# Forty-two rounds of six maxima banks, 118 early pairs, two links of a chain on other engines, and the last projections behind the V products

**Trace summary.** One profiled execution on the slowest core, in us unless ns is written; L12 is line 12 of the kernel. 1 busy time (PEld: TensorE's weight loads), 2 busy tenths in 40 slices (PEclk: granted clock), 3 DMA queues, 4 the chain that ended last, 5 costly groups with the idle time before them and its releaser, 6 DMA issues.

```text
span 861.1 us, 15950 instructions; the slowest of 8 cores (845.8 to 861.1 us)
## 1 busy us (share of the span) xinstructions
PE 821.0 (95%) x6106; PEld 442.5 (51%) x6106; DVE 749.6 (87%) x1206; ACT 670.5 (78%) x1266; POOL 176.4 (20%) x149
## 2 busy tenths in 40 slices
PE   6899998999899999999999999999999999999998
PEld 4798997989885333333333333333333333333224
DVE  4865899899986999999999999999999999999951
ACT  3964544555536898989989889898989999899994
POOL 4741777889852000000000000000000000000000
PEclk9899999999989999999999999999999999999999
DMA  6767992110000003302402310240321000000001
GB/s 175 245 221 219 174 176 67 38 39 3 1 1 2 1 16 57 46 8 44 68 1 35 60 25 13 38 70 1 50 55 14 14 1 14 1 13 10 5 13 49
DMA packets 29828, 44.84 MB, mean 52 GB/s; under 512 B 7924, under 2 KB 20340, under 8 KB 28176
## 3 DMA queue, kind: packets, MB, share of 16 engines
q1 hardware_dynamic: 28376, 43.69, 24.0%
q10 hardware_dynamic: 1376, 0.14, 0.1%
HBM read 27.54 MB, written 11.57 MB: 45 GB/s over the span
## 4 chain that ended last, share of the span: by engine, by line
PE 33%; DVE 33%; issue 1%; ACT 1%; DVEq 0%; ACTq 0%
DVE mx L1331 32%; PE banks L1229 17%; PE banks L1212 8%; PE banks L1197 8%; ACT pr L1317 1%; PE banks L1256 1%; ACT pr L1319 0%; DVE base L1374 0%; DVE nm L134 0%; PE banks L1277 0%; ACT oT L1302 0%; DVE aT L1394 0%; ACT aT L1324 0%; DVE turned L152 0%; PE banks L1283 0%
## 5 line engine op out<-in xcount | busy, mean ns | idle before, releaser
L1331 DVE TENSOR_REDUCE mx<-banks 128x1 f32<-128x512 f32 x800 | 500.0, 682 | 27.7 <-PE banks L1197 26.3
L1317 ACT ACTIVATE pr<-banks 128x512 f32<-128x512 f32 x920 | 475.4, 610 | 53.4 <-PE banks L1212 52.2
L1212 PE MATMUL banks<-qr,kr 64*128 64x512 f32 x1024 | 329.6, 439 | 1.2 <-ACT pr L1317 0.7
L1197 PE MATMUL banks<-kr,qr 62*128 62x512 f32 x800 | 279.3, 439 | 9.8 <-DVE mx L1331 1.5
L1229 PE MATMUL banks<-pr,v 128*32 128x512 f32 x2048 | 272.9, 605 | 0.9 <-ACT oT L1302 0.9
L1212 PEld LDWEIGHTS banks<-qr,kr 64*128 64x128 f32 x1024 | 161.1, 184 | 144.6 <-ACT pr L1317 99.4
L1197 PEld LDWEIGHTS banks<-kr,qr 62*128 62x128 f32 x800 | 129.7, 184 | 153.1 <-ACT pr L1317 93.1
L989 DVE TENSOR_REDUCE mx<-banks 128x2 f32<-128x1024 f32 x112 | 131.7, 1220 | 16.3 <-PE banks L521 16.1
L491 PE MATMUL banks<-xT,experts 64*128 64x512 f32 x768 | 139.2, 402 | 1.0 <-issue 1.0
L491 PEld LDWEIGHTS banks<-xT,experts 64*128 64x128 f32 x768 | 108.0, 192 | 4.4 <-issue 1.2
L503 PE MATMUL banks<-experts,part 64*128 64x256 f32 x768 | 86.2, 285 | 2.9 <-issue 2.9
(11 more groups left out here) (124 smaller groups left out, 431.0 us busy)
## 6 DMA issues: line engine op xcount, KB each, us to landing
kr<-k_parts_d SPq DMA_DIRECT2D x96, 128.0 KB, 5.2
k_parts_d<-part SPq DMA_DIRECT2D x16, 512.0 KB, 4.4
x_place<-in_x SPq DMA_DIRECT2D x8, 512.0 KB, 6.0
qr<-q_parts_d SPq DMA_DIRECT2D x48, 64.0 KB, 2.2
raw<-in_L_ffn_Wg SPq DMA_DIRECT2D x8, 256.0 KB, 7.1
raw<-in_L_ffn_Wu SPq DMA_DIRECT2D x8, 256.0 KB, 5.9
raw<-in_L_ffn_Wd SPq DMA_DIRECT2D x8, 256.0 KB, 6.0
q_parts_d<-part SPq DMA_DIRECT2D x4, 512.0 KB, 4.5
```

What stands on the lines that cost most here:

```text
L1197: nc.tensor.matmul(bank_of("m", n), c.qr[to % SLOTS][r0:r0 + TOP, t * P:(t + 1) * P], c.kr[to % SLOTS][r0:r0 + TOP, b * GT:(b + 1) * GT], ...
L1212: nc.tensor.matmul(bank_of("s", x), c.kr[s % SLOTS][r0:r0 + GROUP, k0:k0 + P], c.qr[s % SLOTS][r0:r0 + GROUP, j * GT:(j + 1) * GT], start= ...
L1317: nc.scalar.activation(pr[:, x % PROBS, :], bank_of("s", x), ACT.Exp).then_inc(st_read, 1)
L1331: nc.vector.reduce_max(c.mx[to % 2][:, grp, t, b:b + 1], bank_of("m", n), AX.X).then_inc(sc_read, 1)
```

**Old kernel.**

| | us |
|---|---|
| measured, median of 3 runs | 865.21 (862.94 to 867.12) |
| the profiled execution's own time | 862.82 |
| its span on the slowest core (core 5) | 861.1 |
| spans of the eight cores | 845.8 to 861.1 |
| PE busy | 821.0 (95%) |
| DVE busy | 749.6 (87%) |
| ACT busy | 670.5 (78%) |
| GpSimd (POOL) busy | 176.4 (20%) |

**Reference program.**

```python
xn = layernorm(x)                              # x: (2, 4096, 256) float32
q, k, v = (heads_of(xn @ W.T + b) for W, b in ((Wq, bq), (Wk, bk), (Wv, bv)))   # 16 heads of 16
probs = softmax((q * 16**-0.5) @ k^T)          # over 4096 keys of the same batch
attn = (probs @ v) @ Wo.T + bo
w = routing_weights(xn, Wr)                    # (tokens, 8 experts)
ffn = sum_e w[e] * ((silu(xn @ Wg[e]) * (xn @ Wu[e])) @ Wd[e])
out = x + attn + ffn
```

**Patch.** Rounds 56 to 111, except the first two of each lap, get a pattern with six maxima in place of seven (42 rounds). Two identical halves of seven bank turns make up that pattern, and the order of heads in the second half is shifted by one so that heads still alternate. The expert stage takes 118 early pairs in place of 112, which leaves 788 banks for attention; the wide rounds begin at round 119 instead of 115, so 77 rounds have the pattern of seven, 42 that of six, and 9 are wide. For the laps whose maxima are complete in the expert stage, the high part is made on ACT and the low part on POOL, one step later, and the turn on DVE at the end of that step. At the end, the projection pieces 0 and 1, which stood before and between the last V products, are moved: piece 0's halves behind each set, piece 1's behind the token sums and the transposes. DVE's addition of piece 1 comes after the last low part.

```diff
+def high_part_on_act(nc, c, lap):
+    nc.scalar.wait_ge(c.max_chain, LINKS * lap + 1)
+    nc.scalar.activation(c.nmp[:, lap % 2, :, 0, :], c.nm[:, :, :], ACT.Identity).then_inc(c.max_chain, 1)
+
+def low_part_on_pool(nc, c, lap):
+    nc.gpsimd.wait_ge(c.max_chain, LINKS * lap + 2)
+    nc.gpsimd.tensor_tensor(c.nmp[:, lap % 2, :, 1, :], c.nm[:, :, :], c.nmp[:, lap % 2, :, 0, :].bitcast(F32), ALU.subtract).then_inc(c.max_chain, 1)
...
-EARLY_PAIRS = 112
+EARLY_PAIRS = 118
...
+        def laps_of(step):
+            return [n // LAP_PAIRS for n in (pair_at(step, place) for place in range(2 * PLACES)) if n is not None and (n + 1) % LAP_PAIRS == 0]
...
             for i in range(STEPS):
+                for lap in laps_of(i - 1):
+                    high_part_on_act(nc, c, lap)
...
                 low_part(i, 1)
+                for lap in laps_of(i - 1):
+                    low_part_on_pool(nc, c, lap)
...
                     if (n + 1) % LAP_PAIRS == 0:
                         dve.wait_ge(pair_read, n + 1)
-                        for step in negate_maxima(nc, c, n // LAP_PAIRS):
-                            step()
+                        negate_maxima(nc, c, n // LAP_PAIRS)[0]()
...
                 pair_maxima(i, 5)
+                for lap in laps_of(i - 1):
+                    negate_maxima(nc, c, lap)[3]()
...
-SEVEN, WIDE = "smmssmsvsmmssmvms", "ssssvssssv"
+SIX, SEVEN, WIDE = "svsmmssmsvsmmssm", "smmssmsvsmmssmvms", "ssssvssssv"
+
+def has_six(r):
+    return 56 <= r < 112 and r % LAP_ROUNDS >= 2
 
 def pattern(r):
-    return SEVEN if r < WIDE_FROM else WIDE
+    return WIDE if r >= WIDE_FROM else SIX if has_six(r) else SEVEN
 
 def maxima_before(r):
-    return min(r * SEVEN.count("m"), LATER_BANKS)
+    return min(sum((SIX if has_six(n) else SEVEN).count("m") for n in range(r)), LATER_BANKS)
...
+        def first_head(r, part):
+            return maxima_before(r) + (part if has_six(r) else 0)
+
         def slot_of(r, i):
             part, rest = divmod(i, SPR // 2)
             odd, turn = divmod(rest, 2)
-            return part, (turn + maxima_before(r)) % 2, odd
+            return part, (turn + first_head(r, part)) % 2, odd
 
         def place(r, part, grp, odd):
-            return part * (SPR // 2) + odd * 2 + (grp + maxima_before(r)) % 2
+            return part * (SPR // 2) + odd * 2 + (grp + first_head(r, part)) % 2
...
+            times_v(SUPERS - 1, ROUNDS - 1, 0)
             pe.wait_ge(early_split, 2)
             project(0, 0)
+            times_v(SUPERS - 1, ROUNDS - 1, 1)
             project(0, 1).then_inc(o_full, 1)
-            times_v(SUPERS - 1, ROUNDS - 1, 0)
-            project_early(1)
-            times_v(SUPERS - 1, ROUNDS - 1, 1)
-            project(1, 1).then_inc(o_full, 1)
...
             last.then_inc(tokens_first, 1)
-            project_early(2)
+            project_early(1)
             pe.wait_ge(divided, 1)
             for t in range(GT // P):
                 last = nc.tensor.transpose(back_bank[:, t * P:(t + 1) * P], quotient[:, t, :], c.ident[:, :])
             last.then_inc(turned_back, 1)
+            project(1, 1).then_inc(o_full, 1)
+            project_early(2)
             project_early(3)
...
-            add_projected(1)
             dve.wait_ge(a_high, 1)
             nc.vector.scalar_tensor_tensor(out=aT[1][last_rows, 1, GT:QN], in0=back_bank[last_rows, :], scalar=c.bv[last_rows, 1:2],
                                            in1=aT[0][last_rows, 1, GT:QN].bitcast(F32), op0=ALU.add, op1=ALU.subtract).then_inc(a_low, 1)
-            add_projected(2)
-            add_projected(3)
+            for i in range(1, OT // 2):
+                add_projected(i)
```

**Estimate beforehand.** DVE was taken to pace attention's rounds of seven and the nine-pair expert steps, ACT the rounds of six. Attention minus 13.1 plus 0.6, expert stage plus 3, end minus 0.6: minus 10.1, so 855.0 us (849.5 to 861.5, 8 in 10).

**Effect.** Faster: a run takes 1.5% less time than it did.

The changed kernel takes 850.88 us (849.88 to 854.26, 4 runs) against 864.78 us before (862.94 to 867.12, 4 runs): a ratio of 0.9845, 95% interval 0.9807 to 0.9882. It is 13.9 us faster by the medians.

The account below looks back on a forecast made before the run.

Parts of the forecast that it names:

- 12.5 us less in attention: Attention stage: 13.1 us less from exchanging rounds of seven and wide rounds for rounds of six, plus 0.6 for the last chain.
- 3 us more in the expert stage: Expert stage: six more pairs, with nine-pair steps bound by DVE, cost plus 3 us, short copies' move included.
- 0.6 less at the end: End: last V products end 1.7 us sooner; moved projections fill most of PE's 0.85 us wait for DVE: minus 0.6.
- The main cause: Expert stage: moving the short copies off DVE was taken to be worth under 1 us alone.
- The rounds of six: Attention: DVE needs 3.73 us, so ACT sets the pace at 4.10 at least; taken as 4.2, 42 rounds cost 176.4 us.
- The last lap's chain: Attention, last lap: chain and eight moves, 5.29 us of them, don't quite fit in the one wide round left: plus 0.6.
- The rival of the prediction: Attention: PE can't refill the ring around V products, rounds of six stay 4.60 us; about 871 us, no separate chance given.

**Why the total was nearly right and its parts were not.**

**What the prediction said.** 10.1 us faster: 12.5 us less in attention, 3 us more in the expert stage for six more pairs with the chain's move included, 0.6 less at the end. Measured: 13.9 us faster by the medians (ratio 0.9845, 0.9807 to 0.9882). Direction and range held, but by luck: by two large errors of opposite sign. In the mean of the eight cores of the two profiled executions attention gave 4.2 us in place of 12.5, the expert stage gave 3.7 where it should have cost 3, and the end gave 1.3 in place of 0.6 (the 1.7 us by which the last sums come sooner counted here): 9.1 us in all.

**The main cause was put at under 1 us.** In the kernel before, DVE makes the high part of the negated maxima (a copy of 128 x 8 numbers) and the low part (a subtraction) also in the expert stage, where POOL is at work; the change puts them on ACT and POOL there. The prediction gave this move less than 1 us. With that move alone in the kernel before, the time fell from 867.29 to 852.97 us (ratio 0.9857, 0.9826 to 0.9887): this is the main cause of the measured outcome. In the expert stage the copy on DVE took 0.80 to 4.53 us, against 0.16 in attention, and it ended when POOL's instruction, or a whole run of them, had ended. For that long DVE freed no bank, PE stood for about 4 us (its weight load waited up to 4.4), and its granted clock was 0.50 for 3 to 7 us around the end of the stop. Cores with three short copies needed 172.4 to 174.0 us for the stage, the core with three long ones 188.6 us; with the move alone all eight needed 170.3 to 172.1 us. Of the 7.7 us that the stage's mean fell by, the long copies account for 5.1 us and what the short ones and the subtractions cost on every core for 2.6 (173.5 us, the mean of the three cores without a long copy, less 170.9). Putting only the copy back on DVE in the changed kernel took its ratio to 0.9908 (0.9882 to 0.9934). The failed step is that the move of two small instructions was priced without their rows in that stage: the trace of before held rows of 4.5 us for the copy, and a wait of PE's weight load for DVE of up to 4.4 us.

**How much of the time is the chain's depends on what stands beside it.** Alone it gave about 12.4 us. With all four links back on DVE in the changed kernel, all else kept, the ratio was 0.9926 (0.9899 to 0.9953) where the changed kernel has 0.9845, so there it was worth about 7 us, and the other parts of the change without it are about 6 us faster than before. The metric is the slowest core, and in the profiled executions 9 of 24 copies were long before, with three on one core, and 3 of 24 here, with at most one on a core. In the mean of the eight cores the expert stage gains 7.7 us by the move alone and 6.2 us in the changed kernel (181.1 to 174.9).

**The six early pairs cost 4.0 us, not 3.** With the chain moved, 112 pairs need 170.9 us and 118 need 174.9, mean of eight cores. They also let the wide rounds begin two rounds sooner, which is worth 2 x (4.60 - 3.69) = 1.8 us in attention. This term was sized well; but the stage as a whole became shorter, -3.7 us in the mean and more on the slowest cores, where plus 3 was forecast.

**The rounds of six were right in mechanism and too large in sum.** A lap is eight rounds; in seven laps the change gives six of the eight rounds six banks of maxima in place of seven. A round of six takes 4.25 us (4.2 forecast, 4.60 for one of seven): ACT then sets the pace, as said. But 42 of them should have given 16.8 us in seven laps and gave 10.5. Of the 6.3 missing, 42 x 0.05 = 2.1 are the round. The other 4.2, or 0.6 a lap, lie in the main where the pattern changes: the first round of a lap takes 0.31 us longer than before, and the first round of six 0.46 us longer than the later ones. The sum took every round at its steady length.

**The last lap's chain cost 2.6 us, not 0.6.** Each lap of scores needs that lap's maxima, moved by DMA. They now end so late that PE waits 2.3 us for their moves, and ACT is idle 2.1 and 1.1 us until the wide rounds flow again. With six fewer rounds of six that stop was gone, and the stretch from round 113 to the last sums fell from 66.2 to 62.7 us. The forecast set the chain and its moves, 5.29 us, against the one wide round between the last maximum and the lap that needs it, and did not count that ACT runs dry and the wide rounds have to fill again.

**In sum the rounds of six are worth about 2 us.** Without them, all else kept, the kernel took 852.72 us (ratio 0.9855, 0.9827 to 0.9882), where the changed one has 0.9845, a difference that the times don't resolve. By the traces 10.2 us are won in seven laps, 5.5 given back by narrow rounds in place of wide ones, 2.6 by the stop. The early pairs cost about as much as that: 4.0 us less the 1.8 they save.

**The end: 1.3 us, not 0.6.** The forecast took the moved projections' worth from a wait of 0.85 us that they fill. The last sums come 1.7 us sooner, and 0.4 us is given back behind them. With the old order put back the traces differ by that, the times by nothing that can be told. PE's wait for the last low part is gone, as forecast.

**The rival of the prediction**, a round of six that still takes 4.60 us because PE can't refill the ring, did not come about: 4.25 us.

**What to carry to other kernels.**

Before costing a small instruction, read its own minimum and maximum over the whole trace: the same copy took 0.16 us in one stage and 4.5 in another, and only the second one mattered. When DVE is what frees PE's banks, keep small copies and two-input operations in SBUF off it while GpSimd works: here the copy took 0.22 us on ACT and the subtraction 0.21 us on GpSimd itself. A stop of PE cost its length and then some microseconds at the lower clock. And when work is thinned in the middle of a pipeline, follow it to the deadline at its end: what isn't done there is done later, in dearer rounds, and the last piece may come too late.

**What the runs showed that I had not expected.**

- A DVE copy can wait for several POOL instructions in a row and not only for the one that runs: 4.48 us against a run of four that ended 0.02 us earlier; in other cases it got in after one of two (0.80 us) and the subtraction behind it waited 1.21 us for the other. What decides between the two was not found.
- The same program spread by 16 us over eight cores in the expert stage, 172.4 to 188.6 us, in the main with how many of its three copies of 8 columns were long. With them on ACT the spread is 1.8 us.
- That the wait is for a shared port is what the Trainium skill's "SBUF — State Buffer", section "Who interferes with whom", says of casts and of a tensor_tensor with two SBUF inputs; the runs show only that the long copies end with POOL's work, within 0.05 us, and are gone when the copy is on ACT.
